# Moving block 1's first q and k, block 2's input rounding and the weights' rounding in the ramp of a fused transformer layer

### Which function is being tuned?

```python
qkv = x @ Wqkv                       # 256 -> 768; 16 heads of 16
q, k = _apply_rope(q, k)
scores = einsum('bhqd,bhkd->bhqk', q, k) / sqrt(d)      # a query sees its last 128 keys
out = einsum('bhqk,bhkd->bhqd', softmax(scores), v)
x = _layernorm(x + out @ Wout)
h = silu(tlin(x, w1_w, w1_s)) * tlin(x, w2_w, w2_s)     # 256 -> 1024
h = gelu(tlin(h, h1_w, h1_s))                           # 1024 -> 1024, exact gelu
h = gelu(tlin(h, h2_w, h2_s))
x = _layernorm(x + tlin(h, w3_w, w3_s))                 # 1024 -> 256
```

### Which lines change?

Block 1's q and k of the first half (A and B, half 0), with their rotation, rounding, store and load, come one step sooner (steps 5 and 7 instead of 6 and 8). The filler has three matmuls in step 6 alone (before in 5 and 7), and step 19 gets filler though it has a use. The rounding of block 2's input moves from step 17's end to step 18, on VectorE behind that step's merge, on GpSimd to the end of the step. The first half of a values' projection goes behind the step's transposes and weighing. ScalarE's rounding of a weight slot goes ahead of its other work behind the exponentials.

```diff
--- before.py
+++ after.py
@@ -46,7 +46,7 @@
 LOAD_X = 10
 SPLIT_X = 17 - 32
 
-LOAD_2, SPLIT_2 = 16, 17
+LOAD_2, SPLIT_2 = 16, 18
 QK_LOAD = (13 - 16, 13 - 16, 3, 4)
 QK_STORES = 4 * 16
 
@@ -55,12 +55,12 @@
 
 WARM_FIRST, WARM_STEP, WARM_TIGHT = 14, 5, 3
 
-TIGHT = (5, 7)
+TIGHT = (6,)
 
 
 EARLY = (("P", 0), ("N", 0))
 
-RAMP_LAST = (("V", 1), ("P", 0), ("P", 1), ("N", 0), ("N", 1))
+RAMP_LAST = (("V", 0), ("V", 1), ("P", 0), ("P", 1), ("N", 0), ("N", 1))
 def in_middle(use):
 
     return use[0] == "N" or use == ("P", NB - 1, 0)
@@ -173,6 +173,15 @@
     return b if b != NB - 1 else None
 
 
+def qk_block(T, step, hf):
+
+
+    if hf == 0 and att_block(T + 1, step) == 1:
+        return 1
+    b = att_block(T, step)
+    return b if (b, hf) != (1, 0) else None
+
+
 def ffn_block(T, step=0):
 
     return att_block(T, FFN_AT + step)
@@ -183,7 +192,7 @@
     uses = []
     for kind, steps in (("A", QK_A), ("B", QK_B), ("V", V_STEP), ("P", PROJ_STEP), ("N", TURN_STEP)):
         for n, step in enumerate(steps):
-            b = (proj_block if kind == "P" else att_block)(T, step)
+            b = qk_block(T, step, n) if kind in "AB" else (proj_block if kind == "P" else att_block)(T, step)
             if b is not None and (b > 0 or step >= 0) and ((kind, n) in EARLY and (kind, b) != ("P", NB - 1)) == early:
                 uses.append((kind, b, n))
     return uses
@@ -615,7 +624,7 @@
 
             for T in range(STEP_END):
                 for hf in range(2):
-                    b = att_block(T, QK_B[hf] + 3)
+                    b = qk_block(T, QK_B[hf] + 3, hf)
                     if b is not None and b > 0:
                         store_high(b, hf)
                         store_low(b, hf)
@@ -634,7 +643,7 @@
                 if T == 2:
                     load_qk(0, 2)
                 for hg in range(NG):
-                    b = att_block(T, QK_LOAD[hg])
+                    b = qk_block(T, QK_LOAD[hg], hg // 2)
                     if b is not None and (b > 0 or hg == 3):
                         load_qk(b, hg)
                 b = att_block(T, SPLIT_X - 2)
@@ -931,7 +940,7 @@
                 for use in uses:
                     if use not in last:
                         misc(*use)
-                if not uses or T == FFN_AT - 1:
+                if not uses or T in (SPLIT_2 + 1, FFN_AT - 1):
                     warm(ps_ffn[2], wq_hi[:, 0, 0:P], wq_hi[:, 1, 0:TB],
                          WARM_TIGHT if T in TIGHT else WARM_STEP)
                 if T >= LAG_TURN:
@@ -1259,6 +1268,9 @@
                     copy_scores(T)
                 if 1 <= T < STEPS * NB + 1:
                     exponentials(T - 1)
+                for j in range(SLOTS):
+                    if T == RAW_STEP[j] + 1:
+                        weight_top(j)
                 for m in HIGH_STEP.get(f, ()):
                     if b is not None:
                         h0_top(b, m)
@@ -1276,12 +1288,9 @@
                     if done is not None:
                         h1_copy(done, m)
                 for hf in range(2):
-                    a = att_block(T, QK_B[hf] + 2)
+                    a = qk_block(T, QK_B[hf] + 2, hf)
                     if a is not None and a > 0:
                         qk_top(a, hf)
-                for j in range(SLOTS):
-                    if T == RAW_STEP[j] + 1:
-                        weight_top(j)
                 if T == WO_STEP:
                     act.wait_ge(wattn_in[2], 16)
                     act.activation(wo_hi[:], wo_f[:], ACT.Copy).then_inc(wattn_hi, 1)
@@ -1327,11 +1336,11 @@
             def rotations(T):
 
                 for hf in range(2):
-                    a = att_block(T, QK_A[hf] + 1)
+                    a = qk_block(T, QK_A[hf] + 1, hf)
                     if a is not None and a > 0:
                         dve.wait_ge(misc_done, MISC_NO["A", a, hf] + 1)
                         rope_first(a, hf, ps_misc)
-                    a = att_block(T, QK_B[hf] + 1)
+                    a = qk_block(T, QK_B[hf] + 1, hf)
                     if a is not None and a > 0:
                         dve.wait_ge(misc_done, MISC_NO["B", a, hf] + 1)
                         rope_second(ps_misc)
@@ -1523,6 +1532,8 @@
                     rotations(T)
                 if T < STEPS * NB:
                     merge(T)
+                if T == SPLIT_2:
+                    x_top(2)
                 if T < FFN_AT - 1:
                     rotations(T)
                 if LAG_TURN <= T < STEPS * NB + LAG_TURN:
@@ -1562,7 +1573,7 @@
                     dve.wait_ge(wattn_hi, 4)
                     dve.tensor_tensor(wo_lo[:], wo_f[:], wo_hi[:].bitcast(F32), ALU.subtract).then_inc(wattn_split, 1)
                 a = split_block(T)
-                if a is not None:
+                if a is not None and a > 2:
                     x_top(a)
                 if T >= STEP_K0:
                     if 4 <= T - STEP_K0:
```

### What does the profiler show before the change?

The page is one execution under the profiler, slowest core; times in us unless marked ns, Lnnn a source line. Parts: engine busy times, 40 slices in busy tenths (PEclk is TensorE's granted clock), DMA queues, the critical chain, the costliest instruction groups (busy, mean ns, idle before and its releaser), DMA issues.

```text
span 1265.1 us, 21736 instructions
## 1 busy us (share of the span) xinstructions
PE 1240.1 (98%) x7246; PEld 999.1 (79%) x7246; DVE 812.4 (64%) x1508; ACT 646.6 (51%) x1858; POOL 515.0 (41%) x540
## 2 busy tenths in 40 slices
PE   9989999999999999999999999999999999999997
PEld 6566777778778778778777778888888888888886
DVE  6989767746856855865865852329667457557544
ACT  4767655644644644644644641456465274274332
POOL 4566423632642542542453661429554025014201
PEclk9999999999999999999999999999999999999999
DMA  6784897886886787687689967897885765674521
GB/s 164 213 236 118 258 334 266 226 286 205 225 278 206 226 269 222 205 257 252 196 230 322 346 237 269 292 340 279 319 327 188 242 214 179 210 258 166 175 92 50
DMA packets 110382, 296.49 MB, mean 234 GB/s; under 512 B 13376, under 2 KB 22208, under 8 KB 110144
## 3 DMA queue, kind: packets, MB, share of 16 engines
q1 hardware_dynamic: 110032, 294.46, 72.5%
q10 hardware_dynamic: 240, 0.66, 0.2%
HBM read 205.93 MB, written 80.22 MB: 226 GB/s over the span
## 4 chain that ended last, share of the span: by engine, by line
PE 90%; DMA 3%; DVE 2%; POOL 2%; SPq 1%; issue 1%; ACT 0%; ACTq 0%; DVEq 0%; POOLq 0%
PE bank L892 39%; PE bank L1047 24%; PE bank L981 7%; PE bank L814 5%; PE bank L802 4%; PE bank L827 4%; PE bank L719 3%; PE bank L739 2%; PE bank L728 1%; DMA ring_raw<-in_wffn 1%; PE bank L899 1%; DMA xT_raw<-in_xT 1%; DMA ring_lo<-w_lo_d 0%; PE bank L782 0%; PE bank L1022 0%
## 5 line engine op out<-in xcount | busy, mean ns | idle before, releaser
L1047 PE MATMUL bank<-op_hi,wc 128*128 128x512 f32 x880 | 281.3, 390 | 0.0
L1722 POOL TENSOR_TENSOR prob<-prob,inv 128x512 f32<-128x512 f32 x128 | 133.2, 1042 | 219.6 <-DVE inv L1376 219.6
L892 PE MATMUL bank<-h_hi,ring_hi 128*128 128x512 f32 x512 | 206.2, 403 | 2.3 <-DVE ring_lo L1445 2.0
L892 PE MATMUL bank<-h_hi,ring_lo 128*128 128x512 f32 x512 | 200.2, 391 | 0.0
L892 PE MATMUL bank<-h_lo,ring_hi 128*128 128x512 f32 x512 | 199.5, 390 | 0.0
L1098 ACT ACTIVATE prob<-merged_s,low 128x128 f32<-128x128 f32 x512 | 198.5, 398 | 0.0
L1047 PEld LDWEIGHTS bank<-op_hi,wc 128*128 128x128 f32 x880 | 165.4, 188 | 33.4
L1047 PE MATMUL bank<-op_lo,wc 128*128 128x512 f32 x440 | 171.9, 391 | 0.0
L1088 ACT ACTIVATE merged_s<-bank 128x256 f32<-128x256 f32 x192 | 63.2, 381 | 197.1 <-PE bank L802 197.1
L1454 DVE TENSOR_TENSOR op_lo<-r,op_hi 128x512 fp32r<-128x512 f32 x112 | 96.8, 868 | 48.7 <-ACT op_hi L1179 48.5
L1352 DVE COPY_PREDICATED merged_s<-take_s,bank 128x256 f32<-128x256 uint8 x192 | 73.9, 440 | 75.9 <-ACT merged_s L1088 75.5
(11 more groups left out here) (143 smaller groups left out, 2565.7 us busy)
## 6 DMA issues: line engine op xcount, KB each, us to landing
ring_hi<-w_hi_d SPq DMA_DIRECT2D x84, 512.0 KB, 5.7
ring_lo<-w_lo_d SPq DMA_DIRECT2D x84, 512.0 KB, 7.1
wc<-wc_d SPq DMA_DIRECT2D x84, 512.0 KB, 3.5
qk_s<-qk_d SPq DMA_DIRECT2D x120, 192.0 KB, 7.1
h_d<-h_s SPq DMA_DIRECT2D x64, 256.0 KB, 5.6
r<-h_d SPq DMA_DIRECT2D x64, 256.0 KB, 6.2
qk_d<-qk_hi SPq DMA_DIRECT2D x28, 512.0 KB, 6.1
wc_d<-wc SPq DMA_DIRECT2D x28, 512.0 KB, 5.0
```

What stands on the lines that cost most here:

```text
L892: mm = pe.matmul(acc[:, :], w, a, start=(first and n == 0), stop=(last and n == 2))
L1047: mm = pe.matmul(ps_tile[m][:, :], wt, a, start=(o in OPENS and kk == 0 and n == 0), stop=(kk == QK - 1 and n == 2), skip_group_check=True)
L1722: pool.tensor_tensor(p[:], p[:], inv[T % 2][:].unsqueeze(2).broadcast_to([P, GH, P]), ALU.mult).then_inc(prob_ready, 1)
```

### How long did it take before?

| | |
|---|---|
| median of three runs | 1268.52 us (1267.14 to 1268.58) |
| the profiled execution's own time | 1267.81 us |
| its span in the profile | 1265.1 us |
| TensorE busy | 1240.1 us, 98% |
| VectorE busy | 812.4 us, 64% |
| ScalarE busy | 646.6 us, 51% |
| GpSimd busy | 515.0 us, 41% |

### What was predicted before the run?

The change was taken to act only in the ramp, with VectorE tightest, and on the weights' first pass; TensorE is busy nearly all the time behind. 1268.5 - 1.0 + 0.5 - 0.2 = 1267.8 us, range 1264.6 to 1270.8.

### Faster or slower?

The edit cost 0.81% of the run time.

The changed kernel took 1278.27 us (median of four runs, 1276.98 to 1279.12) against 1267.87 us before (median of four): a ratio of 1.0081, 95% interval 1.0064 to 1.0099. It is 10.4 us slower. The forecast was 1267.8 us with a range up to 1270.8 us.

The account below looks back on a forecast made before the run.

Parts of the forecast that it names:

- Weights rounded sooner: First pass of the weights: ScalarE's earlier rounding of weight slots gives about 0.2 us, as the transfers set most of that.
- q and k of block 1 one step sooner: Ramp: relieves VectorE's step 7 by about 0.9 us, but GpSimd's step 8 delays a probability tile; together 0.5 us lost.
- The values' projection last in its step: Block 2, step 19: low part ready about 83.9 us instead of 81.2; the wait follows the transposes; clock dip may stay.
- Block 2's input rounded behind the merge: Steps 17 and 18: frees VectorE's 1.05 us of standing still until block 2's input lands; 1 us of gain taken.
- The strongest way to be slower: Ramp: two GpSimd pile-ups stall VectorE by 1.5 us each and the clock dip stays, 1271.5 us; chance of slower 0.13.

### Why was the prediction wrong?

The main cause of the measured outcome is one that the prediction counted as a gain: ScalarE's rounding of the weight slots, put ahead of its other work. That move alone made the kernel 5.5 us slower (1273.76 us beside 1268.23), and with it taken back the changed kernel fell from 1278.27 to 1272.47 us. The rest was lost in the ramp. (A step is one round of the attention loop; the feed-forward net starts at step 24. Lateness in a step is read from the start of VectorE's row minimum in each profile.)

- **Weights rounded sooner, forecast 0.2 us won: the step that failed.** The prediction said that the transfers set when the weights can be rounded, and that is right; the conclusion was not drawn. An operation that waits for a transfer isn't made sooner by a place further forward, and everything behind it in its engine's program waits with it. In step 35 ScalarE sat idle for 6.14 us until the slot had landed, with a finished head to copy; VectorE sat idle for 6.71 us for that copy; the DMA queue's program, which moves the head before it stores and loads weights, came late, and its last load of unrounded weights went out 7.5 us later than the shift of the ramp explains. TensorE waited 4.9 us for low parts instead of 2.0, and its granted clock was 0.91 between 180 and 200 us instead of 1.00. With the rounding directly behind the copy of the heads, and the hidden layer's copies still behind it, the kernel took 1272.59 us and the loss in that stretch was zero: it is the heads.
  The Trainium skill, in "TensorE: Matmul & The Clock Gate", section "Architectural detail: the array is 16× 32×32, not 1× 128×128", states that ScalarE's and VectorE's queues are strict first-in first-out. The trace agrees: the head's copy starts at 187.63 us, right as the rounding ahead of it ends.
- **q and k of block 1 one step sooner, forecast 0.5 us lost (the later probability tile, less 0.9 us of relief in VectorE's crowded step 7): the mechanism was right, the term mis-sized.** The rotation and the first slot's rounding do meet in one step of GpSimd, and the transposes wait 1.62 us for the tile behind them. What was left out is that GpSimd first idles 1.52 us (0.89 before) until VectorE has the products, so the pile-up starts late, and that VectorE, which had almost no slack there, loses for good what it waits. Alone it cost 3.5 us (1271.34 beside 1267.80). In its profiled execution the clock fell behind the wait (0.86 granted between 40 and 60 us) and steps 6 to 12 took 4.3 us longer than before. In the changed kernel, with the same wait of 1.62 us and the clock at 1.00, they took 1.9 us longer.
- **The values' projection last in its step: step 3 was not looked at.** The prediction priced this move for block 2 only, where the low part of the input comes late. It applies to block 1 too, and there it took away the work that had filled TensorE's wait for the probability tile. Alone it cost 2.1 us (1270.35 beside 1268.23). With the clock steady, steps 3 to 6 took 10.68 us with the move and 10.15 without it; in an execution in which the clock fell they took 13.68. Of the four profiled kernels with the move three had that fall, of the four without it none. For block 2, too, it cost about 1 us when it was made alone: the transposes then waited 2.20 us for the probability tile. The price lies in the gap that it opens, through the clock, more than in the order.
- **Block 2's input rounded behind the merge, forecast 1 us won: the term came true only where the clock stayed.** VectorE's 1.05 us of idle time went, and from step 17 to step 18 it took 2.7 us instead of 4.5. The low part came behind a weight slot's, as forecast, and TensorE waited 2.20 us for it. In the changed kernel the clock was 0.91 between 80 and 100 us, as before, steps 19 to 21 took 2.0 us longer, and steps 17 to 24 lost 0.4 us in all. In the profile of the changed kernel with the weights' move taken back, TensorE waited 2.21 us in the same place, the clock stayed at 1.00, and steps 17 to 24 won 1.0 us. The prediction named this stall and the fall of the clock and booked the gain without it. This part was not run by itself: what is read here from the row minima holds it together with the values' late place and the filler in step 19.
- **The strongest way to be slower, two pile-ups of GpSimd that stall VectorE by 1.5 us each and bring 1271.5 us, chance of being slower 0.13.** Both pile-ups happened: the first cost 1.9 us with the clock steady, the second, where the clock fell behind it, turned a gain of 1.0 us into a loss of 0.4. Without the weights' move the kernel took 1272.47 us, close to this branch, but in part by luck: the branch had neither the values' move in step 3 nor the weights.

The three parts that were run alone add up to 0.45 + 0.25 + 0.16 = 0.86% against 0.81% measured for all, and each of these has an interval of 0.1 to 0.2 percentage points to either side, so they are additive as far as can be told. The values' move is an exception when it is taken back: without it the changed kernel is no faster (1279.61 us), because with the rounding in step 18 the early projection then waits 5.26 us ahead of the transposes.

### What carries over to other kernels?

Before an operation is moved forward in an engine's program, look at what it waits for: if that is a transfer, the move hands the wait to everything it overtakes, on that engine and on those that follow it, and the place to put it is behind whatever is ready. When a rule by kind or by step is changed ("this use goes last"), go through every block that the rule reaches, as the gain is argued for one and the loss may come from another. A wait ahead of the transposes cost more than its length where TensorE's clock fell behind it; count filler as useful when it stands in front of such a wait and not when it stands behind.

### What did the runs show of the hardware?

Two executions with the same program up to step 7 and the same idle time (1.23 and 1.24 us) ahead of the transposes of step 3 differed in the clock: 0.83 of full speed granted between 20 and 40 us in one and 1.00 in the other, with 12 projection matmuls in 2.36 and 1.60 us. The same holds for a wait of 1.62 us in step 10: behind it four transposes took 0.66 us in the changed kernel and 1.11 us in the kernel with q and k moved alone. One profiled execution is thus no price for a change that opens a gap on TensorE; seven runs of the changed kernel with the weights' move taken back spread from 1269.0 to 1275.0 us (mean granted clock 0.998 in the two fastest, 0.991 to 0.995 in the three slowest), where 16 of the kernel before spread from 1266.6 to 1270.4.

The Trainium skill, in "TensorE: Matmul & The Clock Gate", section "What's actually happening", says that the window in which the activity is judged is free-running and isn't reset by a kernel's start. The two executions of step 3 agree with that, but no run here shows the window itself.
